# Transposes by DMA in the group bodies and the routed experts, and a first group computed chunk by chunk

## The chip, the cores and the metric

The kernel runs on one core of a Trainium2 chip. The metric is the device time of one execution in microseconds (us); several executions were timed, and one was recorded by the hardware profiler.

## What is computed

One transformer layer on x of 2 x 2048 tokens with D = 512. Every product is taken with both operands split into a high and a low f16 part (three products in place of one), so each row that is to be multiplied exists as 1024 f16 values: 512 high, 512 low.

```python
x = x + _layernorm(attn(_layernorm(x), W_qkv, W_out))
x = x + _layernorm(ffn(_layernorm(x), ...))

# attn: linear in the sequence
q, k, v = split(x @ W_qkv.T)          # 3 x 512 columns
q, k = elu(q) + 1, elu(k) + 1
out = q * cumsum(k * v) / (q * cumsum(k) + 1e-9)   # element by element, along the sequence
return out @ W_out.T * 32 ** (-0.5)

# ffn: shared expert (1408 wide) and the best 2 of 8 experts (352 wide) for each token
shared = (silu(x @ sh_gate_w.T) * (x @ sh_up_w.T)) @ sh_down_w
out = sum over chosen experts e of combine[:, e] * ((silu(x @ gate[e].T) * (x @ up[e].T)) @ down[e].T)
return out + sigmoid(x @ shared_gate_w.T) * shared
```

## The kernel before

**Engines and orders.** Each of the five engines has a program of its own; they meet only at semaphores. TensorE (PE) multiplies, VectorE (DVE) and ScalarE (ACT) work on what it leaves in PSUM banks, GpSimd (POOL) does additions and the indirect DMAs, SyncE (SP) issues the plain DMAs. All five walk the same list of steps, `ORDER` (L73), each doing its own part of a step, so the order of work is written out by hand and each engine takes its instructions strictly in that order.

**Groups.** Tokens go in 8 groups of 512 (`GROUPS`, 4 tiles of 128, `GT`). Body n of `ORDER` does, woven together: the attention of group n (four chunks `qkv` and `div`, then `out`), the layer norm of the input of group n + 1 (`x_stats`, `x_norm`, `x_split`), and the routing and the shared expert of group n - 1 (`logits`, `top`, `rank`, 22 units `sh`). Body 0 (`of_group("first")`) has no shared expert to weave in; bodies 1 to 6 are loops; body 7 (`"last"`) has no next input; then `TAIL_ORDER` does the shared expert of group 7 and the routing plan.

**Transposes of a group.** A product needs its rows with D on the partitions. Step `x_T` transposes the split input of group n + 1, `x_p`, into `xnT_p`, and step `xn2_T` the split second norm of group n, `xn2_p[b]`, into `xn2T_p`. On PE that is `transposes` (L1061): 32 transposes of 128 x 128 into four PSUM banks; `transposed` copies two banks out on ACT (L631) and two on DVE (L766). The next `qkv` of PE (L1084) waits for both copies of both steps, `logits` (L1125) for those of `xn2_T`. `xn2_f`, which `normalize` writes at step `xn2`, lies where `x_p` lies.

**Routed experts.** After the tail, the chosen tokens are worked in 71 tiles of 128, gathered from DRAM in the order of their experts. In step j PE does `x_transpose` of tile j + 1 (8 transposes, L1496; ACT copies them out, L1377), the gate half of tile j, `h_transpose` of tile j - 1 (L1524), the up half of tile j, and `e_down` of tile j - 1. ACT does silu (L1381) and `h_high` (L1385), DVE `hidden` (L1417) and `h_low` (L1421), then `y_out` (L1433). POOL gathers tile j + 4 into one of four buffers `xg` (L1305), and scatters tile j with addition (L1312). In the first five rounds of eight tiles ACT and DVE also split the weights of one expert (`split_high` L643, `split_low` L824); SP loads the weights of the expert after that (`load_expert`), four times during the routed experts.

Of the kernel before, what the change touches and what calls it, by code (L numbers as in the profile page):

```python
# [5 lines left out]
P = 128  # L6
# [17 lines left out]
KC = D // P  # L24
# [93 lines left out]
def build_program(nc, x, w_qkv, w_out, w_gates, w_sh_gate, w_sh_up, w_sh_down, w_gate_up, w_down_main, w_down_tail, out):  # L118
# [21 lines left out]
    with ExitStack() as ctx:  # L140
# [206 lines left out]
        s_xh, s_xl, s_t1, s_t1a, s_t1v = sem("x_hi"), sem("x_lo"), sem("x_T"), sem("x_T_out_act"), sem("x_T_out_dve")  # L347
        s_t2, s_t2a, s_t2v = sem("xn2_T"), sem("xn2_T_out_act"), sem("xn2_T_out_dve")
# [39 lines left out]
        def sync_program(sp):  # L388
# [35 lines left out]

            def body(n, b, i, order):
                for name, k in order:
                    if name == "sh_out":
# [26 lines left out]
                    if name == "xn2":  # L454
                        sp.wait_ge(s_xn2l, n * GT + GT)
                        alone(sp, "sp")
                        sp.dma_start(group_of(xn2_g, b, i), xn2_p[b]).then_inc(s_x2s[b], 16)
                    if name == "xn2_T":
                        sp.wait_ge(s_x2s[b], i * 32 + 32)
# [138 lines left out]
        def act_program(act):  # L598
# [46 lines left out]
            def body(n, b, i, order):  # L645
                first = isinstance(n, int) and n == 0
                for name, k in order:
# [28 lines left out]
                    if name == "x_T":  # L676
                        transposed(n + 1, s_t1, s_t1a, xnT_p)
                        if first:
                            split_shared(5, 2 * KC)
                    if name == "x_split":  # L680
                        x_split(n + 1, xn[1 - b])
                    if name == "xn2_T":
                        transposed(n, s_t2, s_t2a, xn2T_p)
                        if first:
                            split_shared(2 * KC, None)
# [7 lines left out]
                    if name == "sh":  # L693
                        if k:
# [4 lines left out]
                                             scale=inv[:, SHG:SHG + 1]).then_inc(s_sg, 1)  # L699
                    if name == "sh_last":  # L700
                        hidden_high(u0 + UNITS - 1, (odd + UNITS - 1) % 4)
# [4 lines left out]
            transposed(0, s_t1, s_t1a, xnT_p)  # L706
# [6 lines left out]
        def vector_program(dve):  # L713
# [76 lines left out]
            transposed(0, s_t1, s_t1v, xnT_p)  # L790
# [40 lines left out]
            def body(n, b, i, order):  # L831
                first = isinstance(n, int) and n == 0
                for name, k in order:
# [53 lines left out]
                    if name == "x_T":  # L887
                        transposed(n + 1, s_t1, s_t1v, xnT_p)
# [7 lines left out]
                    if name == "xn2":  # L896
                        normalize(LN_X2, n, xn2_f, x_in[b], s_xn2)
# [4 lines left out]
                    if name == "xn2_T":  # L902
                        transposed(n, s_t2, s_t2v, xn2T_p)
                        if first:
                            shared_lows(2 * KC, None)
# [146 lines left out]
        def tensor_program(pe):  # L1052
# [28 lines left out]
            def body(n, b, i, order):  # L1081
                first = isinstance(n, int) and n == 0
                for name, k in order:
                    if name == "qkv":  # L1084
                        s = n * KC + k
                        if k == 0:
                            pe.wait_ge(s_t1a, (n + 1) * (KC // 2))
# [539 lines left out]
```

## Time and profile before

| | |
|---|---|
| median of 3 executions | 1734.41 us (1733.52 to 1737.07) |
| the profiled execution | 1739.73 us, span of its instructions 1738.0 us |
| PE busy | 1538.1 us (88% of the span) |
| DVE, ACT, POOL busy | 1068.8, 673.9, 570.7 us |
| mean granted TensorE clock | 0.950 of full speed |

The span runs from the first to the last instruction. An engine counts as busy while an instruction of its own runs; matmuls are pipelined and overlap, so times on PE are best read from the starts of successive instructions.

### The profile page before, as it was taken

Reading aid. Unit: us, or ns where it says so; the run is one execution under the profiler, and the core shown is the slowest. Engines: PE = TensorE matmul, PEld = TensorE weight load, DVE = VectorE, ACT = ScalarE, POOL = GpSimd, SP = SyncE. Lnnn points to the kernel's source line nnn. Section 1 sums busy time; section 2 is a strip of 40 time slices with the busy share of each in tenths; the row PEclk is TensorE's granted clock in tenths of the full one; section 3 lists DMA queues with packets and bytes.
Section 4 is the critical chain, followed back from the end, with each engine's and each line's share of the span. In section 5 each row is a group of like instructions: output and inputs, shape, how many; then the busy total and the mean of one; then the engine's idle time right before and its main releaser. Section 6 shows DMA issues by size and latency. Waiting matters only on the chain.

```text
span 1738.0 us, 32127 instructions
## 1 busy us (share of the span) xinstructions
PE 1538.1 (88%) x11161; PEld 999.8 (58%) x11162; DVE 1068.8 (61%) x1916; ACT 673.9 (39%) x1072; POOL 570.7 (33%) x533
## 2 busy tenths in 40 slices
PE   2523999999899999999999999989999999999960
PEld 1212667667566666666766766757566666666640
DVE  6767776775586587486586585665345544434347
ACT  3125533443443443443343443324344444333315
POOL 2232224224132332331421431430234433444427
PEclk8766999999999999999999999989999999999985
DMA  9001102202201301300310211133265456555585
GB/s 365 10 0 69 39 30 55 66 26 61 56 21 42 80 27 42 80 24 24 94 32 24 70 51 55 62 125 113 55 135 126 85 130 157 121 123 124 114 256 202
DMA packets 71456, 146.41 MB, mean 84 GB/s; under 512 B 17968, under 2 KB 17968, under 8 KB 69808
## 3 DMA queue, kind: packets, MB, share of 16 engines
q1 hardware_dynamic: 52416, 103.13, 18.6%
q0 software_dynamic: 18928, 41.76, 11.9%
q8 instruction: 74, 1.21, 0.3%
q14 instruction: 38, 0.31, 0.1%
HBM read 91.32 MB, written 53.54 MB: 83 GB/s over the span
## 4 chain that ended last, share of the span: by engine, by line
PE 72%; DVE 16%; issue 5%; DMA 3%; ACT 2%; POOL 1%; POOLq 0%; DVEq 0%; ACTq 0%; SPq 0%
PE bank L1057 16%; PE bank L1058 16%; PE bank L1059 16%; PE bank L1486 7%; PE bank L1488 7%; PE bank L1487 7%; DVE work L864 2%; DMA work<-xn_rows,tok 2%; DVE work L847 2%; PE bank L1066 2%; PE bank L1496 2%; DVE work L752 1%; PE bank L1524 1%; DVE bn_st L1457 1%; DVE expert_w L770 1%
## 5 line engine op out<-in xcount | busy, mean ns | idle before, releaser
L1057 PE MATMUL bank<-work,expert_w 128*128 128x256 f16 (+1 forms) x1792 | 534.2, 298 | 35.8 <-ACT expert_w L658 17.3
L1058 PE MATMUL bank<-work,expert_w 128*128 128x256 f16 (+1 forms) x1792 | 534.1, 298 | 0.0
L1059 PE MATMUL bank<-work,expert_w 128*128 128x256 f16 (+1 forms) x1792 | 533.5, 298 | 0.0
L1486 PE MATMUL bank<-expert_w,work 128*128 (+1 forms) x781 | 259.5, 332 | 3.4 <-issue 2.2
L1488 PE MATMUL bank<-expert_w,work 128*128 (+1 forms) x781 | 259.1, 332 | 0.0
L1487 PE MATMUL bank<-expert_w,work 128*128 (+1 forms) x781 | 259.0, 332 | 0.0
L1057 PEld LDWEIGHTS bank<-work,expert_w 128*128 128x128 f16 x1792 | 176.3, 98 | 116.2 <-issue 22.7
L1058 PEld LDWEIGHTS bank<-work,expert_w 128*128 128x128 f16 x1792 | 176.2, 98 | 77.7 <-issue 4.5
L1059 PEld LDWEIGHTS bank<-work,expert_w 128*128 128x128 f16 x1792 | 176.4, 98 | 64.5 <-issue 5.2
L1312 POOL DMA_INDIRECT ffn_rows<-work,tok x71 | 113.7, 1602 | 261.5 <-DVE work L1433 217.7
L698 ACT ACTIVATE expert_w<-bank,w_inv 128x256 f32<-128x256 f32 x176 | 82.5, 469 | 191.6 <-PE bank L1059 191.4
L1057 PE MATMUL bank<-expert_w 128*128 128x512 f16 x352 | 133.9, 381 | 19.8 <-DVE expert_w L770 19.2
L770 DVE TENSOR_TENSOR expert_w<-expert_w 128x256 f16<-128x256 f32 x176 | 103.0, 585 | 59.7 <-ACT expert_w L635 58.7
L1059 PE MATMUL bank<-expert_w 128*128 128x512 f16 x352 | 133.9, 380 | 0.0
L1058 PE MATMUL bank<-expert_w 128*128 128x512 f16 x352 | 133.9, 380 | 0.0
L972 DVE SCALAR_TENSOR_TENSOR expert_w<-expert_w,h_scale,bank 128x256 f32<-128x256 f32 x176 | 83.6, 475 | 81.6 <-ACT expert_w L698 81.5
L635 ACT ACTIVATE expert_w<-expert_w 128x256 f16<-128x256 f32 x176 | 72.3, 411 | 120.6 <-DVE expert_w L972 120.6
L545 POOL TENSOR_TENSOR expert_w<-expert_w 128x512 f32<-128x512 f32 x32 | 40.7, 1272 | 217.7 <-ACT expert_w L663 217.7
L864 DVE RECIPROCAL work<-work 128x512 f32<-128x512 f32 x32 | 107.0, 3343 | 4.5 <-POOL work L552 4.5
L1488 PEld LDWEIGHTS bank<-expert_w,work 128*128 128x128 f16 (+1 forms) x781 | 76.5, 98 | 54.5
L1486 PEld LDWEIGHTS bank<-expert_w,work 128*128 128x128 f16 (+1 forms) x781 | 76.7, 98 | 47.4 <-issue 4.5
L557 POOL TENSOR_TENSOR work<-work 128x512 f16<-128x512 f32 x32 | 36.9, 1155 | 198.7 <-ACT work L669 184.6
(200 smaller groups left out, 2413.9 us busy)
## 6 DMA issues: line engine op xcount, KB each, us to landing
expert_w<-w_gate_up_in SPq DMA_DIRECT2D x32, 352.0 KB, 3.1
work<-w_gate_up_in SPq DMA_DIRECT2D x8, 1408.0 KB, 6.7
work<-x_in SPq DMA_DIRECT2D x8, 1024.0 KB, 8.8
x_rows<-work SPq DMA_DIRECT2D x8, 1024.0 KB, 4.4
xn_rows<-work SPq DMA_DIRECT2D x8, 1024.0 KB, 4.9
ffn_rows<-expert_w SPq DMA_DIRECT2D x32, 256.0 KB, 2.1
expert_w<-ffn_rows SPq DMA_DIRECT2D x8, 1024.0 KB, 8.5
expert_w<-w_down_main_in SPq DMA_DIRECT2D x16, 256.0 KB, 2.6
```

What stands on the lines that cost most here:

```text
L635: nc.scalar.activation(sh_hp[r][0], sh_h[r], ACT.Copy).then_inc(s_hh, 1)
L698: nc.scalar.activation(sh_act[k % 2], banks[4 + k % 2][:, 0:HALF], ACT.Silu, scale=inv[:, SHG:SHG + 1]).then_inc(s_sg, 1)
L770: nc.vector.tensor_tensor(sh_hp[r][1], sh_h[r], sh_hp[r][0], ALU.subtract).then_inc(s_hl, 1)
L864: nc.vector.reciprocal(sums[r][:, 1, :], sums[r][:, 1, :]).then_inc(s_rec, 1)
L972: nc.vector.scalar_tensor_tensor(sh_h[(odd + k) % 4], sh_act[k % 2], h_scale[:], banks[4 + k % 2][:, HALF:2 * HALF], ALU.mult, ALU.mult).t ...
L1057: nc.tensor.matmul(bank, left[0], right[0], start=first, stop=False)
L1058: nc.tensor.matmul(bank, left[0], right[1], start=False, stop=False)
L1059: return nc.tensor.matmul(bank, left[1], right[0], start=False, stop=last)
L1312: pool.indirect_dma_start(out=ffn_rows, out_offset=bass.IndirectOffsetOnAxis(ap=tok[:, r8, 0:1], axis=0), in_=y_sb[r], in_offset=None, com ...
L1486: nc.tensor.matmul(bank, left[0], right[0], start=first, stop=False)
L1487: nc.tensor.matmul(bank, left[0], right[1], start=False, stop=False)
L1488: return nc.tensor.matmul(bank, left[1], right[0], start=False, stop=last)
```

## The change

Apart from one first transposition of group 0, which stays on TensorE, every transposition of an input becomes a DMA that transposes on its way from SBUF to SBUF. One such DMA takes one tile, 128 rows of 1024 f16 values (256 KB), and leaves 8 blocks of 128 x 128.

- Step `x_T`: SP issues four of them, each when its tile has been split.
- Second norm: SP issues those of tiles 0 and 1 at step `xn2`, ahead of the store of the group, and those of tiles 2 and 3 at step `xn2_T`, when PE has done the last gate and up unit that reads the columns they replace.
- Routed experts: ACT issues the transposition of tile j + 2 right after `h_high` of tile j, when the tile has been gathered; those of tiles 0 and 1 during the tail.
- The copies out of PSUM on ACT and DVE go, and with them the waits on them. `qkv` of the next group waits for `x_T` and for the four projections to be read out of the banks (`s_yo`), no longer for `xn2_T`; `logits` waits for that. DVE waits for the DMAs of `x_T` ahead of step `xn2`, which writes over their source.
- Group 0: the first `qkv` and `out` loop over the chunks of D on the outside, and wait for the weights or the attention of one chunk at a time.

```diff
@@ sync_program
+            def transpose(rows, t, dst, done):
+                sp.dma_start(dst.rearrange("p (c n) -> p c n", c=2 * KC)[:, :, t * P:(t + 1) * P], rows[:, t, :],
+                             transpose=True).then_inc(done, 16)
+
             def body(n, b, i, order):
                 for name, k in order:
+                    if name == "x_T":
+                        for t in range(GT):
+                            sp.wait_ge(s_xl, n * GT + GT + t + 1)
+                            alone(sp, "sp")
+                            transpose(x_p, t, xnT_p, s_t1)
...
                     if name == "xn2":
+                        if not isinstance(n, int) or n:
+                            sp.wait_ge(s_gu, n * UNITS - SHC)
+                            alone(sp, "sp")
+                        for t in range(HT_TILES):
+                            sp.wait_ge(s_xn2l, n * GT + t + 1)
+                            alone(sp, "sp")
+                            transpose(xn2_p[b], t, xn2T_p, s_t2)
                         sp.wait_ge(s_xn2l, n * GT + GT)
                         alone(sp, "sp")
                         sp.dma_start(group_of(xn2_g, b, i), xn2_p[b]).then_inc(s_x2s[b], 16)
                     if name == "xn2_T":
+                        if not isinstance(n, int) or n:
+                            sp.wait_ge(s_gu, n * UNITS)
+                            alone(sp, "sp")
+                        for t in range(HT_TILES, GT):
+                            transpose(xn2_p[b], t, xn2T_p, s_t2)
+                        sp.wait_ge(s_t2, n * 64 + 64)
+                        alone(sp, "sp")
@@ act_program
-                    if name == "x_T":
-                        transposed(n + 1, s_t1, s_t1a, xnT_p)
...
-                    if name == "xn2_T":
-                        transposed(n, s_t2, s_t2a, xn2T_p)
...
+                    if (name, k) == ("sh", 19) and isinstance(n, int) and n == GROUPS:
+                        for r in range(2):
+                            act.wait_ge(s_xg[r], 16)
+                            act.dma_start(xgT[r], xg[r], transpose=True).then_inc(s_xt[r], 16)
@@ vector_program
-                    if name == "x_T":
-                        transposed(n + 1, s_t1, s_t1v, xnT_p)
...
                     if name == "xn2":
+                        if not isinstance(n, int) or n < GROUPS - 1:
+                            dve.wait_ge(s_t1, n * 64 + 64)
+                            alone(dve, "dve")
                         normalize(LN_X2, n, xn2_f, x_in[b], s_xn2)
...
-                        transposed(n, s_t2, s_t2v, xn2T_p)
@@ tensor_program
                         if k == 0:
-                            pe.wait_ge(s_t1a, (n + 1) * (KC // 2))
-                            pe.wait_ge(s_t1v, (n + 1) * (KC // 2))
                             if first:
-                                pe.wait_ge(s_wlo, SPLIT_QKV)
+                                pe.wait_ge(s_t0a, KC // 2)
+                                pe.wait_ge(s_t0v, KC // 2)
+                                for kc in range(KC):
+                                    pe.wait_ge(s_wlo, kc + 1)
+                                    for r, made in enumerate((s_q, s_k, s_v)):
+                                        last = products(banks[r][:], [p[:, r * D:r * D + P] for p in qkv_p[kc]],
+                                                        [p[:, kc, :] for p in xnT], kc == 0, kc == KC - 1)
+                                        if kc == KC - 1:
+                                            last.then_inc(made, 1)
+                                continue
                             else:
-                                pe.wait_ge(s_t2a, n * (KC // 2))
-                                pe.wait_ge(s_t2v, n * (KC // 2))
+                                pe.wait_ge(s_t1, n * 64)
+                                pe.wait_ge(s_yo, n * GT)
...
                     if name == "out":
-                        pe.wait_ge(s_al, n * KC + KC + 2)
                         if first:
                             pe.wait_ge(s_wlo, SPLIT_ATTN)
+                            pe.wait_ge(s_kv, KC)
+                            for kc in range(KC):
+                                pe.wait_ge(s_al, kc + 1 + 2)
+                                for t in range(GT):
...
                     if name == "logits":
-                        pe.wait_ge(s_t2a, n * (KC // 2))
-                        pe.wait_ge(s_t2v, n * (KC // 2))
+                        pe.wait_ge(s_t2, n * 64)
+                        pe.wait_ge(s_yo, n * GT)
@@ pool_experts
-                    pool.wait_ge(s_xt, j + XG_AHEAD - XG_RING + 1)
+                    pool.wait_ge(s_xt[u % 2], scatters_of(j, u) + 16)
@@ act_experts
+            def x_transpose(j, u, loads):
+                act.wait_ge(s_xg[u % XG_RING], loads * 16 + 16)
+                act.wait_ge(s_eu, j - 1)
+                alone(act, "act")
+                act.dma_start(xgT[u % 2], xg[u % XG_RING], transpose=True).then_inc(s_xt[u % 2], 16)
...
             def step(j, u):
-                if is_before(j, LAST):
-                    x_out(j + 1, (u + 1) % 2)
                 silu(j, u % 2)
                 h_high(j, u % 2)
+                if is_before(j, LAST - 1):
+                    x_transpose(j + 2, u + 2, (j + 2) // XG_RING if isinstance(j, int) else ring_of(u + 2))
@@ tensor_experts
-            def gate_up(j, r, between=lambda: None):
+            def gate_up(j, u, between=lambda: None):
...
-                pe.wait_ge(s_xo, j + 1)
+                pe.wait_ge(s_xt[u % 2], scatters_of(j, u) + 16)
...
             def step(j, u):
-                if is_before(j, LAST):
-                    x_transpose(j + 1, (u + 1) % XG_RING, (j + 1) // XG_RING if isinstance(j, int) else ring_of(u + 1))
-                gate_up(j, u % 2, lambda: h_transpose(j - 1, (u + 1) % 2))
+                gate_up(j, u, lambda: h_transpose(j - 1, (u + 1) % 2))
                 e_down(j - 1, (u + 1) % 2)
```

## Rows read from the trace of the kernel before

**Rows 1.** Busy time by stage: a loop body; the routed experts.

```profile
core 0: us, PE busy (x) PEld busy (x) DVE busy (x) ACT busy (x) POOL busy (x), PEclk, DMA share, GB/s
576.00:715.00 139.00, 137.52 (x1024) 91.39 (x1023) 94.24 (x169) 58.36 (x98) 42.40 (x40) 1.00 0.20 53
1222.00:1682.00 460.00, 452.68 (x3337) 285.64 (x3337) 206.62 (x391) 171.79 (x248) 177.90 (x137) 0.99 0.57 127
```

**Rows 2.** Timeline of body 3, DVE and PE: start, duration (us), line, operation, count.

```profile
541.03 2.50 DVE L759 SCALAR_TENSOR_TENSOR work<-work 128x512 f16<-128x512 f32 x4 [9.53 <-ACT work L625]
...
561.60 1.92 DVE L752 TENSOR_SCALAR work<-work,mean_var,rstd 128x512 f32<-128x512 f32 x4 [0.75 <-POOL rstd L524]
...
575.21 0.27 PE L1059 MATMUL bank<-work,expert_w 128*128 128x256 f16 x1
...
576.62 1.95 PE L1066 MATMUL bank<-ident,work 128*128 128x128 f16 x32
578.40 0.38 PE L1057 MATMUL bank<-expert_w 128*128 128x512 f16 x1
...
588.76 0.17 PE L1057 MATMUL bank<-gates_hi,work 128*128 128x9 f16 x1
```

**Rows 3.** Timeline of the routed experts: their start, and one quiet tile.

```profile
1222.38 0.61 PE L1496 MATMUL bank<-ident,work 128*128 128x128 f16 x8 [1.55 <-issue]
...
1225.50 0.47 PE L1486 MATMUL bank<-expert_w,work 128*128 x1 [0.29 <-issue]
...
1308.30 0.61 PE L1496 MATMUL bank<-ident,work 128*128 128x128 f16 x8
1308.75 0.31 PE L1486 MATMUL bank<-expert_w,work 128*128 x1
...
1310.54 0.50 PE L1524 MATMUL bank<-ident,work 128*128 128x128 f16 x6
...
1312.05 0.98 POOL L1305 DMA_INDIRECT work<-xn_rows,tok  x1 [0.30 <-issue]
...
1312.66 0.38 PE L1486 MATMUL bank<-expert_w,work 128*128 x1
...
1313.55 0.50 ACT L1385 ACTIVATE work<-work 128x352 f16<-128x352 f32 x1 [2.25 <-DVE work L1417]
...
1314.61 0.61 PE L1496 MATMUL bank<-ident,work 128*128 128x128 f16 x8
```

**Rows 4.** DMA issues by line: count, KB each, median us from issue to landing.

```profile
xn_rows<-work SPq DMA_DIRECT2D x8, 1024.0 KB, 4.9
ffn_rows<-expert_w SPq DMA_DIRECT2D x32, 256.0 KB, 2.1
```

**Rows 5.** The gathers of the routed tiles (L1305), 256 KB each.

```profile
DMA to landing us min/median/max: 3.4/4.4/9.2
```

**Rows 6.** As rows 1: routed tiles without, and with, plain loads beside them.

```profile
1230.00:1280.00 50.00, 50.00 (x378) 32.10 (x377) 23.55 (x44) 20.19 (x29) 17.74 (x14) 1.00 0.38 65
1500.00:1600.00 100.00, 100.00 (x748) 63.66 (x747) 40.38 (x80) 33.20 (x48) 40.16 (x32) 1.00 0.58 125
```

**Rows 7.** Timeline of body 0 and the start of body 1.

```profile
33.99 0.58 PE L1057 MATMUL bank<-work,expert_w 128*128 128x512 f16 x1 [8.32 <-DVE expert_w L739]
...
44.44 0.75 DVE L842 SCALAR_TENSOR_TENSOR expert_w<-expert_w,w_inv,bank 128x512 f32<-128x512 f32 x1 [0.59 <-PE bank L1059]
...
136.55 2.47 DVE L743 BATCH_NORM_STATS2 bn_st<-work 128x6 f32<-128x512 f32 x4 [1.23 <-ACT work L675]
...
141.99 3.24 PE L1066 MATMUL bank<-ident,work 128*128 128x128 f16 x32 [6.20 <-DVE work L759]
...
145.97 3.80 DVE L752 TENSOR_SCALAR work<-work,mean_var,rstd 128x512 f32<-128x512 f32 x4
...
165.28 3.53 PE L1066 MATMUL bank<-ident,work 128*128 128x128 f16 x32 [20.05 <-DVE work L900]
...
177.45 0.17 PE L1057 MATMUL bank<-gates_hi,work 128*128 128x9 f16 x1
```

## What the change should do to the time
> **What bounds the kernel now.** I read the busy time by stage first. In a loop body PE works 137.52 of 139 us, in the routed experts 452.68 of 460, and no other engine comes near [rows 1]; what leaves PE there shortens the run. Body 0, ahead of that, and the final norms behind it do not hang on PE. Next came the timeline of PE around the steps that go. In a body, the 32 transposes of `xn2_T` hold the next matmul up from 576.62 to 578.40, 1.79 us without a wait on either side [rows 2]; those of `x_T` take the same. In a routed tile the eight transposes take 1308.30 to 1308.75, 0.45 us of a period of 6.31 [rows 3]. Then I read what the DMAs of like size take to land [rows 4, 5], how busy the DMA engines are beside the routed tiles [rows 6], and last the chain of waits through body 0, where each step waits for the one before it, so latencies count and not throughput [rows 7].
>
> **Part 1, PE time removed.** Thirteen block transposes of groups overlap with full PE work: `x_T` in bodies 1 to 6, `xn2_T` in bodies 1 to 7. 13 x 1.79 = 23.3 us. Of the 71 routed tiles, 69 are transposed inside the loop: 69 x 0.45 = 31.1 us. The first two stand at the start of the stage with nothing over them: PE transposes, ACT copies out, PE transposes, 3.1 us until the first gate matmul (1222.38 to 1225.50) [rows 3]; issued in the tail they are ready by then: 3 us. The copies on ACT and DVE cost nothing now, since PE runs through them; their removal gives nothing outside body 0.
>
> **Part 2, the unknown: how long one transposing DMA of 256 KB takes from issue to landing, call it L.** The trace has none. The nearest rows are plain transfers of the same size: 2.1 us for the store of a 256 KB tile by SP [rows 4], and 3.4 to 9.2 us, median 4.4, for a gather [rows 5]. I take 4.4, the median of a 256 KB transfer among the traffic of the routed tiles, and keep 2.1 and 9.2 for the range.
>
> For transposes the Trainium skill ("VectorE: DVE Perf Modes", section "The three transpose paths") gives 1309 ns for a 128 x 128 block on the DMA crossbar against 390 ns on TensorE, and its rules prefer TensorE where PSUM is a fit destination. If the eight blocks of one DMA add up, L would be an estimated 10.5 us; that speaks against this change, and is the page beside rival S below. Another page ("Advanced Engine Details and Errata", section "X-Bar Transpose (TRN2)") has them as fast as ordinary DMAs, 350 to 400 GB/s, some 0.7 us for the data by estimate; by that the losses of part 3 go and the time would be about 1670. No row here shows either.
>
> **What L may be without being seen, routed tiles.** ACT issues tile j + 2 after `h_high` of tile j, which ends (1313.55 + 0.50) - 1312.66 = 1.39 us after the end of the up half [rows 3]. PE needs the result at the gate of tile j + 2; in between lie `e_down`, gate, `h_transpose` with up, `e_down` = 1.95 + 1.79 + 2.12 + 1.95 = 7.81 us [rows 3]. So L is hidden up to 6.4 us. Beyond, the chain issue, landing, gate, `h_transpose`, up, issue closes over two tiles: period = (L + 1.79 + 2.12 + 1.39) / 2, which is 5.86, the new PE time, at 6.4, and the old 6.31 at L = 7.3. With 4.4 the stage is PE-bound at 5.86.
>
> The DMA on ACT delays the silu of the next tile. Its issue lies between 0.4 us (a plain one on SP) and 1.6 us (the descriptors of a scatter on POOL). Gate of the next tile ends 1.95 + 1.79 - 1.39 = 2.35 us after `h_high`, and its silu may slip on until the up half ends, 2.1 us more, as `hidden` waits for both: costs nothing up to about 4 us. If that cover is gone, `h_high` and `h_low` are late, and PE waits for them at its next `h_transpose`.
>
> A second new wait: ACT stands in line behind the gather. Gather j + 4 is issued at 1312.05, 3.75 us into its step; ACT reaches the transposition of that tile one period and 5.3 us after that step's start: lead 5.86 + 5.3 - 3.75 = 7.4 us. The median gather of 4.4 fits, the slowest of 9.2 is 1.8 us late, and silu and the transposition are queued behind it.
>
> **Groups.** `x_T`: four DMAs from the last `x_split` (541.03 + 2.50) to the second norm on DVE (561.60, without the copies some 1.3 us earlier) [rows 2]: 16 us, enough for L + 3 x 3. `xn2_T`: tiles 2 and 3 are issued when the last unit ends (575.21 + 0.27) and `logits` is reached at 588.76 - 1.79 = 587.0 [rows 2]: 11.5 us for two, while 4.4 and half of it again for the second is 6.6. Hidden; covered by the last `down` steps and `qkv` 0. In body 7 no `qkv` follows, only 3.9 us of `down`: 6.6 - 3.9 = 2.7, a loss of 3 us once. SP passes its later issues (input load, `sh_out`, weight pieces) some 10 us late; none is used before the next body is well on its way.
>
> **Part 3, losses to traffic.** During the four weight loads the gather and the transposition are both slow. At the worst, 9.2 in place of 4.4: 1.8 us for the gather and 9.2 - 6.4 = 2.8 for the transposition, 4.6 each time, 18 us. At the best nothing. I take 10.
>
> **Part 4, body 0.** First `qkv`: 36 matmuls begin at 33.99 when the last chunk is split, and `v` releases DVE at 44.44 [rows 7]. Chunk by chunk only 9 remain after the last split, about 4 us; ACT's four passes follow, and DVE can start at 41: 3.4 us. `out`: DVE waits 1.23 us for ACT [rows 7], as its own weight splits keep it until then; not more than 1.2 comes back, however early PE ends. `x_T`: DVE leaves `x_split` at 142.0 and starts the norm at 145.97; without copies it goes on at once: 4.0. Second norm to `logits`: 165.28 to 177.45 = 12.2 us now [rows 7]. After the change `qkv` 0 no longer waits for it and runs early, but the two late DMAs stand behind the store of 1 MB on SP's queue, 4.9 us [rows 4], then 6.6: 11.5. So 0.7 to about 6, if the store hardly holds them up; I take 2, less some for a PE that comes to it from idle. Sum 10, bounds 3 and 14.
>
> **Sum.** 23.3 + 31.1 + 3 + 10 - 3 - 10 = 54.4 us. Against the profiled execution, 1739.73, that is 1685; this execution lies 5.3 above the median of the runs, so the median should come to 1680. Own range: no losses but 1 in the tail, body 0 at 14, gives 70, 1664; losses 18 + 6 and body 0 at 3 give 36, 1698.
>
> **Rivals.**
> - *S, slower: the transposing DMA takes longer than its cover.* Place: gate of the routed tiles. At L = 9.2 the period is (9.2 + 5.3) / 2 = 7.25: 69 x 0.94 = 65 us more than before. In the groups 9.2 + 4.6 = 13.8 against 11.5 costs 2.3 x 6 = 14, the tail 10, which eats the 23 of part 1; body 0 gains nothing; total 1734 + 65 = 1799, and more if two DMAs of a queue do not overlap. It decides from L = 7.8 on: there the routed tiles lose 17 and part 3's 10, and the rest gains as much. For it: no row shows a transposition by DMA, and gathers reach 9.2 in this stage. Against: the median is 4.4, stores take 2.1. By the page with 1309 ns a block this is what would happen, and worse.
> - *C, the DMA engines are the new bound, half the gain goes.* They are busy 0.38 with gather and scatter alone and 0.58 with the loads of the residual [rows 6]: 0.58 x 6.31 = 3.7 us a tile, so 2.2 of the new 5.86 are free. If a transposition fills them longer than that, the tiles beside loads keep the old period: part 1's 31 becomes 15, part 3 goes to 18, the tail to 6: 1734 - 23 - 15 - 3 - 7 + 24 = 1710. Against: gather and scatter together take 0.38 x 6.31 = 2.4, so one transfer of 256 KB about 1.2.
> - *N, no change to be seen*: the transposes were free, or POOL or DVE bounds the tile at 6.3. Against: PE starts successive matmuls without a gap across them [rows 2, 3], DVE is busy 40 of 100 us [rows 6]. 1734.
>
> **Chances.** Forecast 0.62, C 0.15, S 0.18, N 0.05. Forecast and C are faster, 0.77; same (within 0.2%, about 3.5 us, what a measurement here can tell) 0.04; slower, S and a little of N, 0.19. The range leaves out most of S (L above 8.1) and the gain beyond 78 us: 1656 to 1750.
>
> **What would show it.** Right: no L1066 and L1496 rows beyond group 0's; starts of gate to gate of 5.86 us in quiet tiles; transposing DMAs landing in 3 to 6 us, over 6.4 only beside weight loads; loop bodies 3.6 us shorter; `logits` of body 1 near 167. Wrong: PE idle ahead of the gate, released by a DMA on `xg`, in every tile (S); DMA share near 1 in 1500 to 1600 (C); ACT held long by its own issue, with PE waiting at `h_transpose`; or DVE waiting at the second norm for `x_T`, which would mean that four DMAs in a row need over 16 us.

## The result and the profile after

The changed kernel takes 1725.45 us (median of six, 1718.13 to 1728.47), beside 1734.3 for the kernel before on the same chip: ratio 0.9938, 95% interval 0.9917 to 0.9959. A gain of 54 us was forecast, some 9 came. The time lies inside the range, far from the 1680 named. In the profiled executions the gain is 1739.73 - 1725.85 = 13.9 us, and the trace splits it in two. The first `h_transpose` of the routed experts starts at 1200.24 us after 1233.60: 33.4 us gained, where parts 1, 2 and 4 give 23.3 + 3 + 10 - 3 = 33.3. From there to the last `h_transpose` the stage takes 465.2 us after 444.2: 21.0 lost, where 31.1 - 10 = 21.1 were to be gained. The rest of the run is 1.5 us shorter. That the first part comes out to a tenth is luck of this execution: in seven further traces, below, whose groups are the same, the first `h_transpose` starts 0.7 to 8.8 us later (1200.95 to 1208.99), and body 2 takes 140.6 to 143.8 us there, 137.7 here. The 13.9 is also more than the 9 of the medians, as the profiled execution of the kernel before was 5.3 us above its median.

First the stages, as in [rows 1, 6]: a loop body, the quiet start of the routed experts, a stretch around a weight load, the hundred microseconds beside residual loads, and the last burst of residual loads.

```profile
core 0: us, PE busy (x) PEld busy (x) DVE busy (x) ACT busy (x) POOL busy (x), PEclk, DMA share, GB/s
547.00:686.00 139.00, 137.61 (x980) 90.80 (x978) 92.88 (x169) 54.43 (x96) 48.79 (x46) 1.00 0.28 73
1193.00:1250.00 57.00, 56.86 (x369) 34.28 (x370) 27.72 (x52) 15.60 (x26) 22.19 (x16) 0.97 0.64 109
1250.00:1275.00 25.00, 17.88 (x109) 10.31 (x108) 7.95 (x15) 4.03 (x7) 6.37 (x6) 0.86 0.83 179
1500.00:1600.00 100.00, 98.53 (x655) 59.29 (x653) 42.43 (x85) 17.86 (x34) 43.63 (x34) 1.00 0.90 168
1620.00:1650.00 30.00, 18.67 (x115) 10.87 (x114) 7.16 (x14) 2.82 (x6) 7.15 (x7) 0.83 0.92 184
```

PE is full in the body, in the quiet tiles and nearly so beside the spread residual loads. It loses 7 us of 25 at the weight load and 11 of 30 at the last burst, and after PE has stood idle the granted clock is 0.50 (1.2 GHz) for some 3 us, which is why these two rows show 0.86 and 0.83. Quiet tiles, then one tile at a weight load, in the timeline (as [rows 3]):

```profile
1217.89 0.50 PE L1550 MATMUL bank<-ident,work 128*128 128x128 f16 x6
1223.76 0.50 PE L1550 MATMUL bank<-ident,work 128*128 128x128 f16 x6
1229.62 0.50 PE L1550 MATMUL bank<-ident,work 128*128 128x128 f16 x6
...
1249.11 0.36 SPq L415 DMA_DIRECT2D work<-w_gate_up_in  x1
1249.65 0.35 SPq L416 DMA_DIRECT2D work<-w_down_main_in  x1
1250.18 0.35 SPq L418 DMA_DIRECT2D work<-w_down_tail_in  x1
1250.60 1.31 ACTq L1413 DMA_TRANSPOSE work<-work  x1
...
1264.70 0.47 PE L1520 MATMUL bank<-expert_w,work 128*128 x1 [7.12 <-issue]
1268.11 0.50 PE L1550 MATMUL bank<-ident,work 128*128 128x128 f16 x6
...
1620.85 5.24 SPq L1271 DMA_DIRECT2D expert_w<-x_rows  x8
1622.13 1.35 ACTq L1413 DMA_TRANSPOSE work<-work  x1
...
1640.44 0.47 PE L1520 MATMUL bank<-expert_w,work 128*128 x1 [11.33 <-issue]
```

The quiet period is 5.86 us, to the hundredth as forecast. SP then issues the three parts of an expert's weights, 2.1 MB, within 1.5 us; ACT's transposing DMA follows at 1250.60, on time, and PE stands at the gate half that needs it until 1264.70, 14.1 us after the issue. "Issue" in the brackets is a wait to which the profile gives no releaser. The trace does hold the sixteen signals by which each DMA reports to its semaphore, and the last of them, counted here as its landing, settles it: this DMA's came at 1264.51, 13.9 us after the issue and 0.2 us before PE went on, and that of the one issued at 1622.13 at 1640.25, 18.1 us after, again 0.2 us before PE. 14.1 less the cover of 6.4 is 7.7, near the 7.12 of the row; the half clock after it makes the excess of that period 8.9. Counted as period less 5.86 from the starts of `h_transpose`, the four weight loads cost 8.9, 8.8, 8.7 and 10.3 us (before: 1.2 to 1.4 over its 6.31), two tiles beside single residual loads 2.4 and 1.7, and the burst of eight residual loads at 1620.85 13.0. With some single tiles of 1 us or less, all excesses above 0.3 us sum to 55.5; before it was 5.2.

By these signals ACT's 71 transposing DMAs take 4.6 us to land in the median, and 60 of them stay below 6.4. The others stand beside loads: 13.6 to 15.2 us at the four weight loads (8.3 to 10.5 for the next tile's at three of them), 8.3 and 9.1 beside single residual loads, 18.1 and 14.9 at the last burst.

What the queues moved in 1250 to 1256, and then in 1258 to 1264 (packets, MB, share of the 16 DMA engines; q1 is SP's plain loads, q0 gather and scatter, q10 the transposing DMAs):

```profile
q1 hardware_dynamic: 154, 1.50, 64.4%
q0 software_dynamic: 179, 0.44, 36.0%
q10 hardware_dynamic: 43, 0.01, 0.8%
...
q10 hardware_dynamic: 1298, 0.32, 62.7%
q0 software_dynamic: 224, 0.52, 51.6%
q1 hardware_dynamic: 372, 0.14, 21.2%
```

One transposing DMA moves as some 1050 packets of about 250 bytes. In the first 6 us the load's packets, of some 10 KB on the average, go through, and 43 of the transposition's do, though it was issued half a microsecond after the last part of the load. Most of the others follow when the load has all but drained.

The last burst looks different. Its packets are smaller, a residual tile going in runs of 2 KB. In 1626 to 1634:

```profile
q1 hardware_dynamic: 721, 1.31, 74.1%
q10 hardware_dynamic: 1071, 0.27, 19.7%
```

By 1634 as many packets have gone through on ACT's queue as one transposition has, but the next one, issued at 1627.99, may have a part in them, and the signals of the first come only from 1634.86 to 1640.25.

Body 0, as [rows 7]: `kv` on DVE, the statistics of `out`, the norm behind `x_split`, the second norm, `logits`.

```profile
40.81 0.75 DVE L866 SCALAR_TENSOR_TENSOR expert_w<-expert_w,w_inv,bank 128x512 f32<-128x512 f32 x1
...
133.11 2.46 DVE L767 BATCH_NORM_STATS2 bn_st<-work 128x6 f32<-128x512 f32 x4
...
138.40 3.79 DVE L776 TENSOR_SCALAR work<-work,mean_var,rstd 128x512 f32<-128x512 f32 x4
...
153.31 1.92 DVE L776 TENSOR_SCALAR work<-work,mean_var,rstd 128x512 f32<-128x512 f32 x4 [1.42 <-POOL rstd L548]
...
165.83 0.19 PE L1080 MATMUL bank<-gates_hi,work 128*128 128x9 f16 x1 [11.60 <-DMA work<-work]
```

### The profile page after: what moved, and what is told of

Its sections match the earlier page's. It is cut to its first block, busy times and chain, and to the rows that moved or that the text cites. A ratio compares the mean times of both kernels' runs of the same rounds, so it can differ in the third digit from the quotient of the medians.

```text
span 1724.1 us, 30130 instructions
## 1 busy us (share of the span) xinstructions
PE 1490.3 (86%) x10113; PEld 942.0 (55%) x10114; DVE 1049.7 (61%) x1886; ACT 575.9 (33%) x971; POOL 579.9 (34%) x533
## 3 DMA queue, kind: packets, MB, share of 16 engines
q0 software_dynamic: 18928, 41.76, 12.6%
## 4 chain that ended last, share of the span: by engine, by line
PE 69%; DVE 17%; issue 7%; DMA 3%; ACT 2%; POOL 1%; SPq 1%; DVEq 0%; ACTq 0%; POOLq 0%
PE bank L1080 15%; PE bank L1081 15%; PE bank L1082 15%; PE bank L1520 8%; PE bank L1521 7%; PE bank L1522 7%; DVE work L888 2%; DVE work L871 2%; DMA work<-work 2%; DVE work L776 2%; PE bank L1550 1%; DVE expert_w L763 1%; DVE bn_st L1491 1%; DVE expert_w L794 1%; DVE w_max L803 1%
## 5 line engine op out<-in xcount | busy, mean ns | idle before, releaser
L1520 PE MATMUL bank<-expert_w,work 128*128 (+1 forms) x781 | 263.3, 337 | 49.3 <-issue 44.1
L1521 PE MATMUL bank<-expert_w,work 128*128 (+1 forms) x781 | 262.6, 336 | 0.0
L1522 PE MATMUL bank<-expert_w,work 128*128 (+1 forms) x781 | 262.1, 336 | 0.0
L1342 POOL DMA_INDIRECT ffn_rows<-work,tok x71 | 121.8, 1715 | 274.3 <-DVE work L1467 215.6
L1520 PEld LDWEIGHTS bank<-expert_w,work 128*128 128x128 f16 (+1 forms) x781 | 77.4, 99 | 108.5 <-issue 58.4
L1522 PEld LDWEIGHTS bank<-expert_w,work 128*128 128x128 f16 (+1 forms) x781 | 77.5, 99 | 55.5
L1521 PEld LDWEIGHTS bank<-expert_w,work 128*128 128x128 f16 (+1 forms) x781 | 77.6, 99 | 50.7
```

Source lines behind the costliest of these rows:

```text
L1342: pool.indirect_dma_start(out=ffn_rows, out_offset=bass.IndirectOffsetOnAxis(ap=tok[:, r8, 0:1], axis=0), in_=y_sb[r], in_offset=None, com ...
L1520: nc.tensor.matmul(bank, left[0], right[0], start=first, stop=False)
L1521: nc.tensor.matmul(bank, left[0], right[1], start=False, stop=False)
L1522: return nc.tensor.matmul(bank, left[1], right[0], start=False, stop=last)
```

## The experiments

The theory is **Q**: a transposing DMA queues behind bursts of plain loads, and the tile that needs it waits. Its rivals: **H**, part of the loss sits in the groups; **A**, the gaps have another cause than the loads; **D**, the sum of the traffic counts and not its bunching. Within Q: **P**, the transposing DMA's own form makes it late, or **B**, a backlog that any copy would meet. "Excess" is a period of the routed tiles less 5.86 us (6.31 where TensorE transposes); "stage" runs from the first `h_transpose` to the last; "landing" is counted from the issue to the last signal of ACT's DMA, as above. The ratio is to the kernel before on the same chip; where it has no interval, a single execution stands beside one profile.

| kernel | us | ratio (95%) | stage | excess at the four weight loads | at the last burst |
|---|---|---|---|---|---|
| before | 1734.3 | | 444.2 | 1.2 to 1.4 | none |
| changed | 1725.45 | 0.9938 (0.9917 to 0.9959) | 465.2 | 8.7 to 10.3 | 13.0 |
| groups_only | 1715.11 | 0.986 (0.9829 to 0.9892) | 443.9 | 1.0 to 1.7 | none |
| experts_only | 1756.02 | 1.0098 (1.0071 to 1.0125) | 464.2 | 7.0 to 9.8 | 14.0 |
| no_loads | 1698.87 | 0.9757 (0.9724 to 0.979) | 427.5 | no loads | 13.9 |
| half_load | 1697.83 | one | 434.3 | 0.2 to 1.8 | 13.4 |
| plain_copy | 1693.82 | 0.9746 (0.9717 to 0.9775) | 419.0 | 1.7 to 2.9 | 0.5 |
| copy_small | 1718.29 | one | 447.8 | 6.7 to 7.0 | 7.5 |
| load_blocks | 1741.29 | one | 476.0 | 8.7 to 11.1 | 12.6 |
| load_small | 1713.16 | one | 447.4 | 0.5 to 0.8; then 4.0 to 6.1, one to three tiles on | 12.3 |
| spread_both | 1687.28 | 0.9692 (0.9658 to 0.9726) | 424.9 | up to 3.5 | none |
| late_x_in | 1679.76 | 0.9655 (0.9631 to 0.968) | 421.6 | up to 0.8 | none |

**groups_only**: the change in the groups and body 0 alone; the routed experts are transposed by TensorE as before.

```diff
@@ act_experts
-                if is_before(j, LAST - 1):
-                    x_transpose(j + 2, u + 2, (j + 2) // XG_RING if isinstance(j, int) else ring_of(u + 2))
+                if is_before(j, LAST):
+                    x_out(j + 1, (u + 1) % 2)
@@ tensor_experts
+                    x_transpose(j + 1, (u + 1) % XG_RING, (j + 1) // XG_RING if isinstance(j, int) else ring_of(u + 1))
```

> The group bodies and group 0 as changed, the routed experts as before (8 transposes on TensorE a tile, copied out by ScalarE). Theory Q (the forecast's parts 1 and 4 hold for the groups; all that is missing went in the routed experts, where the transposing DMA waits behind bursts of loads): the routed experts begin about 29 to 30 us earlier than before (the 3 us at their start come back) and take their old 456 us: 1704 us, 21 faster than the changed kernel. Rival H (the groups gain less and something else in the routed experts gains): nearer 1715 or above.

23 us came, ratio 0.986: the groups alone gain more than the whole change does. But the 1704 expected for Q was missed, and 1715 is the time named for H. Some 7 of the 30.3 us are missing (23.3 + 10 - 3), so H has a part in it, though not in the changed kernel's own trace, whose routed experts start 33.4 us earlier than before. Body 2, from `logits` to `logits`, takes 141.5 us where 141.7 - 3.6 = 138.1 was due. Its start in the timeline:

```profile
297.18 0.41 SPq L489 DMA_DIRECT2D work<-x_in  x1
297.92 1.02 SPq L442 DMA_DIRECT2D ffn_rows<-expert_w  x2
299.27 8.92 SPq L449 DMA_DIRECT2D expert_w<-w_gate_up_in  x2
...
306.71 0.89 DVE L974 TENSOR_REDUCE expert_max<-expert_w 128x704 f32 x1 [2.80 <-DMA expert_w<-w_gate_up_in]
...
311.26 0.50 PE L1076 MATMUL bank<-expert_w 128*128 128x512 f16 x1 [3.13 <-DVE expert_w L790]
```

SP, which now waits for `xn2_T`, issues the input load, two stores and then the first weight piece at 299.27, just after the body's `logits` at 298.90. The piece lands 7.4 us later behind the 1 MB load, DVE waits for it 2.80 us and PE for DVE 3.13. In the changed kernel's own trace PE waits 0.41 us at that place, while in 300 to 320 us all eight other traces with this order in the groups have PE busy for 16.5 to 17.2 us only (19.59 there). What decides it from one execution to the next stays open.

**experts_only**: the complement, only the routed experts by DMA.

```diff
@@ sync_program
-                    if name == "x_T":
-                        for t in range(GT):
-                            sp.wait_ge(s_xl, n * GT + GT + t + 1)
-                            alone(sp, "sp")
-                            transpose(x_p, t, xnT_p, s_t1)
@@ act_program
+                    if name == "x_T":
+                        transposed(n + 1, s_t1, s_t1a, xnT_p)
```

> Only the routed experts are transposed by DMA; the groups keep TensorE. If the loss sits wholly in the routed experts (four weight loads at 9 to 10 us, the residual's last eight loads at 13, less 31 us of TensorE's time), the stage is 14 to 21 us longer than before, and the run is that much slower: ratio 1.008 to 1.012, 1750 to 1758 us. Rival: the loss needs the change in the groups (later issues of SP, a later start of the loads); then the run gains the 31 us less some 10, ratio about 0.988.

16.7 us slower than before. The stage is 20.0 longer, with the same gaps in the same places. So the loss belongs to the routed experts, and the rival that it needs the groups falls.

**no_loads**: leaves out the four weight loads in the loop; expert 3's weights are split again in their place.

```diff
@@ sync_experts
-                sp.wait_ge(s_elo, m * NP + (EARLY + 1) * NP)
-                alone(sp, "sp")
-                load_expert(m + EARLY + 1, 1)
@@ act_experts
-                split_high(m + EARLY, 1, m + 1, p)
+                split_high(m + EARLY, 1, 1, p)
```

> The changed kernel without the four weight loads that SP issues during the routed experts (the weights of experts 4 to 7 in order are left out: those of expert 3 are split again). Theory Q: the four gaps of 14.6 to 16.1 us between tiles fall to the quiet 5.86, 36 to 38 us less: 1688 us; the gap of 18.8 near the end, at the burst of residual loads, stays. Rival A (ScalarE is late: its own issue of 1.3 us, the weight splits, or its wait for the gather hold the transposition up): the gaps stay, 1725 us.

The four gaps are gone and the stage is 37.7 us shorter, as expected; A falls. The gap of 13.9 us at the last residual loads stands as it did. The time is 11 us above the 1688 expected: the routed experts start 7.8 us later than in the changed kernel's trace.

**half_load**: each of the four loads brings only the gate and up part, 1408 KB.

```diff
@@ sync_experts
-                load_expert(m + EARLY + 1, 1)
+                load_gate_up(m + EARLY + 1)
```

> Each of the four weight loads in the loop brings only the gate and up part, 1408 KB of 2.1 MB; the down weights are left out and stay those of an earlier expert. If the transposing DMA waits for the burst to drain, the gap falls with the bytes: some 9 us less 0.7 MB at about 180 GB/s (some 4 us), so 4 to 6 us at each load. If the gap has another cause than the bytes in flight, it stays at 8.8 to 10.3.

0.4, 1.8, 0.8 and 0.2 us, less than the 4 to 6 expected. Two thirds of the load leave a tenth of the excess. Landing is 6.8 to 8.3 us here, so most of it lies under the cover of 6.4; only what goes beyond is seen. Another cause than the load is out.

**plain_copy**: in the routed experts a plain copy of the same 256 KB in place of the transposing DMA; nothing is transposed.

```diff
@@ act_experts
-                act.dma_start(xgT[u % 2], xg[u % XG_RING], transpose=True).then_inc(s_xt[u % 2], 16)
+                act.dma_start(xgT[u % 2], chunked(xg[u % XG_RING], 2 * KC)).then_inc(s_xt[u % 2], 16)
```

> The changed kernel with a plain copy of the same 256 KB from xg to xgT in the routed experts in place of the transposing DMA (what is multiplied there is not transposed: that part of the computation is changed). Theory P (the transposing DMA lands late in a burst because it goes as some 1050 packets of 250 bytes that take turns with packets of kilobytes): the copy, with packets of 2 KB, lands like a gather, within 9 us: gaps of 3 us or less over a quiet tile, 1685 to 1695 us. Rival B (the engines simply work off the backlog, whoever is in it): the gaps shrink by a fifth at most, 1715 to 1725 us.

P holds: 1.7 to 2.9 us at the loads, 0.5 at the last burst, stage 419.0. The copy lands in 4.2 us in the median of 71, 8.2 to 8.8 at the weight loads and at most 7.1 at the last burst. A plain copy of 256 KB, at the same place and from the same queue, hardly waits. B falls. Three differences are left between the copies: the transposition, the number of packets, and the time that ACT takes to issue them.

**copy_small**: the plain copy again, but 126 of every 128 columns, so that it can't move in long packets.

```diff
@@ act_experts
-                act.dma_start(xgT[u % 2], chunked(xg[u % XG_RING], 2 * KC)).then_inc(s_xt[u % 2], 16)
+                act.dma_start(xgT[u % 2][:, :, 0:126], chunked(xg[u % XG_RING], 2 * KC)[:, :, 0:126]).then_inc(s_xt[u % 2], 16)
```

> As plain_copy, but each of its eight chunks per row is copied short by 2 of 128 columns, so that the plain copy moves as 1024 packets of 252 bytes, as many as the transposing DMA has; nothing is transposed. If the number of packets is what makes the transposing DMA late beside a burst, this plain copy is late too: gaps of 8 to 10 us at each of the four loads, and about 13 at the residual's last loads; time about that of the changed kernel, 1720 to 1730. If it is the transposition itself, the gaps stay at those of plain_copy, 1 to 4 us, and the time at about 1694.

ACT's queue over the whole run (packets, MB, share), in plain_copy:

```profile
q10 hardware_dynamic: 10224, 18.62, 2.9%
```

and in copy_small; then copy_small's tile at the first weight load in the timeline:

```profile
q10 hardware_dynamic: 72048, 18.33, 4.8%
```

```profile
1257.33 0.36 SPq L415 DMA_DIRECT2D work<-w_gate_up_in  x1
1257.87 0.35 SPq L416 DMA_DIRECT2D work<-w_down_main_in  x1
1258.40 0.35 SPq L418 DMA_DIRECT2D work<-w_down_tail_in  x1
1259.14 0.66 ACTq L1413 DMA_DIRECT2D work<-work  x1
...
1271.00 0.47 PE L1520 MATMUL bank<-expert_w,work 128*128 x1 [4.98 <-issue]
```

Nearly the same bytes in seven times the packets, and the gaps are back without any transposition: 6.7 to 7.0 us, and about 1 in the tile after, 7.6 to 8.0 together. The copy is waited for until 11.9 us after its issue, and lands in 11.5 to 11.8 at the four loads (12.4 at the last burst). The stage is 28.8 us longer than plain_copy's, of the 46.2 that part the changed kernel from plain_copy. The gaps are smaller than the 8 to 10 and 13 expected. So the packets make most of the lateness at the weight loads; some 1 to 3 us of each, and 5.5 of the 13.0 at the last burst, are left to the transposition or to its longer issue on ACT, which this run does not tell apart.

**load_blocks**: the four weight loads written in runs of 256 bytes, read in one piece; some bytes are left out and the weights stand in wrong places.

```diff
+                    n = (z - o) // 66
+                    w = src[bass.ds(e, 1)].rearrange("o p n -> (o p) n")[:, 0:n * 64].rearrange("p (a n) -> p a n", n=64)
+                    to = stage[1][0:rows, o:o + n * 66].rearrange("p (a n) -> p a n", n=66)[:, :, 0:64]
+                    sp.dma_start(to, w).then_inc(s_ld[1], 16)
```

> The four weight loads are written in runs of 64 values (256 bytes), with two columns left free between runs, so that they come in packets as small as those of the transposing DMA; some 3 per cent of the bytes are left out and the weights stand in wrong places. If small packets lose their turns against large ones, the transposition now gets its share and the gaps shrink to 3 us or less, though the load itself may take longer. If the bytes in flight alone decide, the gaps stay at 8 to 10 us or grow.

The gaps stayed at 8.7 to 11.1, but the edit did not do what was meant, as q1 and q10 show for 1254 to 1262, the 8 us after a transposing DMA was issued (packets, MB, share):

```profile
q1 hardware_dynamic: 247, 0.89, 59.6%
...
q10 hardware_dynamic: 113, 0.03, 5.5%
```

The load still came in packets of 3.6 KB, and beside these 113 packets of the transposition got through. Landing is 13.5 to 16.3 us, so packets of 3.6 KB in the load did as much harm as larger ones. Whether small ones do, it does not decide.

**load_small**: as load_blocks, but 64 of every 66 columns are read too, so the source is in runs as well.

```diff
-                    w = src[bass.ds(e, 1)].rearrange("o p n -> (o p) n")[:, 0:n * 64].rearrange("p (a n) -> p a n", n=64)
+                    w = src[bass.ds(e, 1)].rearrange("o p n -> (o p) n")[:, 0:n * 66].rearrange("p (a n) -> p a n", n=66)[:, :, 0:64]
```

> The four weight loads are read and written in runs of 64 values (256 bytes), two columns left out after each on both sides, so that every packet of the burst is as small as one of the transposing DMA; some 3 per cent of the bytes are left out. If large packets push the small ones aside turn by turn, the transposition now shares evenly with the burst and the gaps fall to 3 us or less. If the bytes in flight alone decide, they stay at 8 to 11 us.

The same two queues for 1253 to 1261, and then the timeline:

```profile
q1 hardware_dynamic: 3935, 1.01, 66.0%
...
q10 hardware_dynamic: 1056, 0.26, 18.5%
```

```profile
1252.46 0.41 SPq L428 DMA_DIRECT2D work<-w_gate_up_in  x1
1253.05 7.68 SPq L428 DMA_DIRECT2D work<-w_down_main_in  x1
1253.90 1.28 ACTq L1422 DMA_TRANSPOSE work<-work  x1
1257.12 0.50 PE L1559 MATMUL bank<-ident,work 128*128 128x128 f16 x6
1260.32 1.32 ACTq L1422 DMA_TRANSPOSE work<-work  x1
1260.91 4.17 SPq L428 DMA_DIRECT2D work<-w_down_tail_in  x1
1263.20 0.50 PE L1559 MATMUL bank<-ident,work 128*128 128x128 f16 x6
...
1269.10 0.50 PE L1559 MATMUL bank<-ident,work 128*128 128x128 f16 x6
1271.45 0.98 POOL L1344 DMA_INDIRECT work<-xn_rows,tok  x1 [6.81 <-DMA tok<-token_lists]
```

Now a whole transposition, 1056 packets, goes through beside 3935 packets of the load, more bytes of it than load_blocks moved in the same time. The transposition lands in 7.1 to 7.3 us at the four loads, and the tiles follow at 6.1 and 5.9 us during the burst. A gap does come, 4.4 us in the tile after these (4.0 to 6.1 over the four loads), but by another way: the small runs hold SP's queue for 7.68 and 4.17 us, the next token list is late, and POOL's gather waits 6.81 us for it. The same wait, 6.3 to 7.8 us, stands behind each of the four loads. What was expected of small packets holds for the transposition; bytes in flight as the only cause falls.

**spread_both**: the weights of an expert in seven pieces, one a tile, and the last eight residual loads spread over six tiles; the same bytes.

```diff
@@ sync_experts
-                load_expert(m + EARLY + 1, 1)
+                    if u:
+                        sp.wait_ge(s_elo, m * NP + EARLY * NP + u)
+                        alone(sp, "sp")
+                        load_piece(m + EARLY + 1, u - 1)
...
-                sp.wait_ge(s_ey, 2 * TOK_TILES + u // 4)
+                sp.wait_ge(s_ey, 2 * TOK_TILES + u * 3 // 4)
@@ act_experts
+                act.wait_ge(s_lp[p], m * 16 + 16)
```

> The changed kernel with the same bytes loaded, spread out: each weight load in seven pieces, one a tile, each issued when the piece that it overwrites has been split; the last eight residual tiles over five tiles of work in place of two at once. Theory Q (only the burst does harm): gaps mostly gone, 1675 to 1685 us. Rival D (the DMA engines have no room left with the transposes, so the same bytes cost the same): stalls of a few us in most tiles beside loads, 1710 to 1725 us.

Ratio 0.9692, the time a little above the 1675 to 1685 expected: D falls, as nothing was taken from the traffic. The pieces also cut the packets of the gate and up weights from 11 to 2.8 KB, but by load_blocks 3.6 KB would not have sufficed, and the residual loads have the same packets as before. The stretch of the last residual loads in spread_both (columns as in the first fence):

```profile
1600.00:1630.00 30.00, 30.00 (x203) 18.11 (x202) 13.15 (x27) 5.25 (x10) 9.85 (x7) 1.00 0.99 196
```

PE is full although the DMA engines are busy 0.99, more than the 0.92 at which the changed kernel lost 11 us. What is left is up to 3.5 us at the weight pieces and 4.6 beside residual loads.

**late_x_in**: spread_both, with the input load of the groups behind the first two weight pieces of the next body.

```diff
@@ sync_program
-                        sp.dma_start(x_in[b], group_of(x_g, b, i + 1)).then_inc(s_x[b], 16)
...
+                    if (name, k) == ("max", 1) and not (isinstance(n, int) and n + 1 >= GROUPS):
+                        sp.dma_start(x_in[bo], group_of(x_g, bo, io)).then_inc(s_x[bo], 16)
```

> As spread_both (weight loads of the routed experts one piece a tile, the last residual loads one a tile), and in the groups the 1 MB input load is issued behind the first two weight pieces of the next body instead of ahead of them. If the late weight piece costs body 2 its waits, that body falls from some 142 to 136 us or less, and the run comes to about 1681, ratio 0.965 to 0.967. Rival: the wait only moves, to the norm that needs the input, and the time stays at 1687.

The waits of body 2 at its start are gone: in 300 to 320 us PE is busy 19.77 us, 16.66 in spread_both (19.59 in the changed kernel's own trace, with the old order). The body shrinks from 143.8 to 140.6 us, not to 136, and not beyond what the old order shows too, 137.7 to 143.8: 1.1 us came back at a wait near its end (6.7 us where 5.6 stood, with no releaser named), which the kernel before has there too (4.5 us in experts_only, whose groups are the same). The time is the lowest seen, 1679.76, but the intervals of the two overlap, so the step from 1687 is not settled. Both beat the kernel before and the changed one.

## Why the prediction was wrong, step by step

- **Part 1 was right in its prices.** Loop bodies went from 134.7 to 131.0 us, about two times 1.79; quiet tiles from 6.31 to 5.86. Its sum is not quite reached: from the first `logits` to the first `h_transpose` of the routed experts 21.7 us came, where 23.3 + 3 - 3 gives 23.3. The 1.6 that body 0 gave beyond its 10 hide this in the total.
- **Part 2, L, was right for tiles without loads beside them.** 4.4 was taken; ACT's transposing DMAs land in 4.6 us in the median, SP's in 3.3 (3.1 to 7.3). No quiet tile waits. The issue takes 1.25 us in the median on either queue, inside the 0.4 to 1.6, and no quiet tile shows a wait for it. The tail's `logits` waited 1.3 us here and 3.2 in groups_only, for the 3 of the sum. The 10.5 us that the Trainium skill's 1309 ns a block ("VectorE: DVE Perf Modes", "The three transpose paths") would make by estimate is not what the trace shows: eight blocks take 3.3 to 4.6 us, so they don't add up.
- **Part 2, SP's later issues, was wrong.** That "none is used before the next body is well on its way" fails for the first weight piece: 2.80 us on DVE and 3.13 on PE in groups_only, in body 2. In the changed kernel's own trace it cost 0.41.
- **Part 3 failed, and with it the forecast.** "At the worst, 9.2 in place of 4.4 ... 4.6 each time, 18 us" took the slowest gather for the slowest transposing DMA. Beside a weight load it landed in 13.6 to 15.2 us, and each load cost 9 to 10, the half clock after it included. The burst of eight residual loads, where it landed in 18.1 and 13 us were lost, was not in the sum at all: by [rows 6] a share of 0.58 looked like room, and the step went by mean shares where the loads come in bursts. The excess sums to 55.5 us after 5.2, where 10 were allowed; 55.5 - 5.2 - 10 = 40.3 is, between the two profiled executions, the whole of the missing 54.4 - 13.9 = 40.5. By the medians 5 more are missing, which is how far the profiled execution of before lay above its median.
- **Part 4 was right in sum, by two steps that missed in opposite ways.** From [rows 7]: `kv` is 3.6 us earlier (3.4 forecast), the statistics of `out` 3.4, so nothing more came there (1.2 forecast), the norm behind `x_split` another 4.1 (4.0), `logits` another 4.0 (2): 11.6 for the 10. The agreement of the sum is luck in part.
- **Rivals.** S named the mechanism, PE idle at the gate for its transposition, but put it in every tile; it came large in five of the 69, and the groups outweighed it. C does not hold: at a share of 0.90 PE was busy 98.5 of 100 us, and in spread_both at 0.99 all the time. N falls with the 5.86. A full set of DMA engines by itself did no harm; a burst of larger packets ahead of small ones did.

Shown: the gate waits for the transposing DMA (its landing 0.2 us before PE at both gaps looked at), bursts cause this lateness (no_loads, spread_both), the count of its packets makes most of it at the weight loads (plain_copy against copy_small), and it goes when the load's packets are as small (load_small), not when they have 3.6 KB (load_blocks). How the DMA engines choose between the queues is argued, not shown. The Trainium skill has each DMA engine take turns between queues and drain a whole packet of one before it goes to the next ("DMA: Bandwidth & Descriptors", "Queues, rings and completion order"); a packet is there a group of some 9 to 17 descriptors, and no run here shows that the packets counted by the profile are the same. In direction it fits 43 small packets beside 154 large ones, and 1056 beside 3935 as small. The Trainium skill's sentence that "TRN2 transpose DMAs are as fast as regular DMAs" ("Advanced Engine Details and Errata", "X-Bar Transpose (TRN2)") nearly holds in the median of the routed tiles, where 4.6 us stand beside 4.2 for the plain copy, and not beside a weight load, 13.6 to 15.2 beside 8.2 to 8.8. Not settled: what the transposition adds on its own, why its last signals come so late at the last burst, and why body 2 of the groups waits at both ends in most executions.

## What to carry to other kernels

A DMA's landing time in quiet stretches says nothing of the same DMA beside a burst: count its packets and those of the loads that run with it, not only the busy share. A transfer of many small packets with a fixed deadline needs the large loads around it cut into pieces and spread in time, which here turned 9 us of gain into more than 50. When work moves from TensorE to a DMA, look for the moments when loads are issued together, and price those one by one.

## What the runs showed of the hardware

- A transposing DMA of 256 KB from SBUF to SBUF moved as some 1050 packets of about 250 bytes. It landed in 3.3 us in the groups (median of 60) and 4.6 us in the routed experts (median of 71), and in 13.6 to 15.2 us beside a load of 2.1 MB. A plain copy of the same bytes moved as 10224 / 71 = 144 packets, landed in 4.2 us (median of 71) and in 8.2 to 8.8 beside such a load.
- Loads in runs of 256 bytes held the issuing queue when one was issued behind another (load_small): the first, the largest, took 0.41 us to issue, the one of 480 KB behind it 7.68, against 0.35 for the plain load. A plain copy cut into packets of 252 bytes cost ACT 0.66 us to issue, a transposing one 1.25 to 1.5.
- A PE that stood idle for 7 us went on at half clock (granted 0.50 in the trace) for some 3 us, so the two gaps shown cost 8.9 and 13.0 us for waits of 7.1 and 11.3.
